# The closing RK4 steps of a fused kernel: which products TensorE sums itself, and where the base of stages 1 and 2 is made

### Which function is being tuned?

```python
def _mlp(y, W1, b1, W2, b2, W3, b3):
    h = jnp.tanh(y @ W1.T + b1)          # 128 -> 512
    h = jnp.tanh(h @ W2.T + b2)          # 512 -> 512
    return h @ W3.T + b3                 # 512 -> 128

def _rk4_step(y, dt, params):
    f = lambda z: _mlp(z, *params)
    k1 = f(y)
    k2 = f(y + dt / 2 * k1)
    k3 = f(y + dt / 2 * k2)
    k4 = f(y + dt * k3)
    return y + dt * (k1 + 2 * k2 + 2 * k3 + k4) / 6

y0 = x[:, 0]                             # 16 images x 128 channels
_, ys = jax.lax.scan(interval, y0, None, length=S - 1)   # 255 steps
```

### What does the change do?

In the plain steps the groups become {0, 1}, {2}, {3}: blocks 0 and 1 are summed by TensorE alone, so their H matmuls become separate h and l (40 matmuls a layer where there were 36), and VectorE reduces blocks 2 and 3 one by one. The order of the matmuls and the PSUM layout are new. VectorE no longer forms VS in stage 0; it writes XA, the whole base of stage 1, and GpSimd makes from it the half-precision pairs IA (stage 1) and IB (stage 2) and VS. The second layers of stages 1 and 2 then inject one joint base, four matmuls, in place of CI and UI, eight.

```diff
--- before.py
+++ after.py
@@ -81,13 +81,13 @@
 PT = SUB * B
 
 
-SPREAD, OFFSET, FULL_AT = 336, 176, B
-SPLIT = ((0,), (1, 2), (3,))
-SPLIT_OF = (0, 1, 1, 2)
+SPREAD, OFFSET, FULL_AT = 344, 0, 2 * B
+SPLIT = ((0, 1), (2,), (3,))
+SPLIT_OF = (0, 0, 1, 2)
 COPIES = 2
 SPLIT_ORDER = [(w[0], int(w[1]), int(w[2])) for w in (
-    "L03 L02 L00 L01 h00 L20 L12 L10 L22 h10 H02 L21 L11 L31 L32 h20 h30 H22 L30 l20 H21 H01 H12 H11 H31 H32 l10 "
-    "l00 l30 H33 H13 H23 L33 L23 H03 L13").split()]
+    "L11 L10 h00 L13 L00 h10 h11 h01 L01 L02 L12 h20 L21 L20 l10 l00 H12 l01 L32 h31 L30 h21 l11 l21 L31 H22 l20 "
+    "h30 H02 l30 l31 H32 L22 L03 H23 H33 H03 H13 L23 L33").split()]
 
 
 def build(nc, scores, x, wkq, wv, wr, bkq, bv, br, wg, w1, b1, w2, b2, ck, cb, r1, r2, r3, r3n, rb1, rb2, rb3, ident,
@@ -257,8 +257,8 @@
         def split_count(s, j, lay):
             return 8 * (s - S_PLAIN) + 2 * j + lay
 
-        SIXTEEN_AT = (OFFSET, TILE + 2 * B, TILE + 4 * B, 2 * TILE)
-        COPY_STRIDE = (4 * B, 4 * B, 4 * B, 2 * B)
+        SIXTEEN_AT = (0, SPREAD, TILE, 2 * TILE + 4 * B)
+        COPY_STRIDE = (4 * B, 4 * B, 2 * B, 2 * B)
 
         def flat(lay):
             return PSUM[:, 5 * lay:5 * lay + 3].rearrange("p k n -> p (k n)")
@@ -271,7 +271,12 @@
             return flat.rearrange("p (m x) -> p m x", m=MC)[:, :, 0:B]
 
         SPLIT_SUM, SPLIT_FULL = (tuple(spread(lay, OFFSET + c) for lay in range(2)) for c in (0, FULL_AT))
-        PAIRED = tuple((PS[5 * lay + 1][:, 2 * B:6 * B], PS[5 * lay + 2][:, 0:2 * B]) for lay in range(2))
+        PAIRED = tuple((PS[5 * lay + 1][:, 0:2 * B], PS[5 * lay + 2][:, 4 * B:6 * B]) for lay in range(2))
+
+        C0, C0_TWO_THIRDS, XA, XB, XT, ZERO = (SC[:, bass.ts(n, MC * B)] for n in range(6))
+        IA, IB = (SC[:, bass.ts(6 + n, MC * B)].bitcast(F16).rearrange("p (m c b) -> p m c b", m=MC, c=2) for n in range(2))
+
+        x_const, x_ah, x_al, x_t, x_b, x_bh, x_bl, x_v = (sem("x_" + k) for k in ("const", "ah", "al", "t", "b", "bh", "bl", "v"))
 
         o_s, o_tr, o_c, o_out = (sem("o_" + k) for k in ("s", "tr", "c", "out"))
         block = ctx.enter_context(nc.Block())
@@ -461,7 +466,31 @@
                 base_low(S_OUT + i)
                 store(S_OUT + i)
                 gp.wait_ge(o_tr, i + 1)
+            def form(a):
+                return a.rearrange("p (m b) -> p m b", m=MC)
+
+            g.memset(ZERO, 0.0)
+            g.tensor_scalar(C0, CW[:, :, :].rearrange("p m b -> p (m b)"), 3.0, None, ALU.mult)
+            g.tensor_scalar(C0_TWO_THIRDS, CW[:, :, :].rearrange("p m b -> p (m b)"), 2.0, None, ALU.mult).then_inc(x_const, 1)
+            gp.wait_ge(x_const, 1)
+
+            def bases(s):
+                n = s - S_PLAIN + 1
+                gp.wait_ge(rk_u, 4 * s + 1)
+                g.tensor_tensor(XB, XA, C0, ALU.add).then_inc(x_b, 1)
+                g.tensor_scalar(XT, XA, -1.0 / 3.0, None, ALU.mult).then_inc(x_t, 1)
+                g.tensor_tensor(IA[:, :, 0], form(XA), form(ZERO), ALU.add).then_inc(x_ah, 1)
+                gp.wait_ge(x_t, n)
+                g.tensor_tensor(VS[:, :], XT, C0_TWO_THIRDS, ALU.add).then_inc(x_v, 1)
+                gp.wait_ge(x_ah, n)
+                g.tensor_tensor(IA[:, :, 1], form(XA), IA[:, :, 0], ALU.subtract).then_inc(x_al, 1)
+                gp.wait_ge(x_b, n)
+                g.tensor_tensor(IB[:, :, 0], form(XB), form(ZERO), ALU.add).then_inc(x_bh, 1)
+                gp.wait_ge(x_bh, n)
+                g.tensor_tensor(IB[:, :, 1], form(XB), IB[:, :, 0], ALU.subtract).then_inc(x_bl, 1)
+
             with gp.Fori(S_PLAIN, STEPS) as s:
+                bases(s)
                 base_low(s)
                 store(s)
             gp.wait_ge(rk_y, STEPS + 1)
@@ -805,13 +834,13 @@
                 step(S_OUT + i, False, lambda slot, i=i: give(i, slot))
             def split_inject(lay, ident, what, start):
                 copies = COPIES if start else 1
-                mm(repeated(lay, 0, B, copies), ident[:, :], what[:, 0, 0].unsqueeze(1).to_broadcast([128, copies, B]),
-                   start=start, stop=False)
-                mm(SPLIT_SUM[lay][:, 0], ident[:, :], what[:, 0, 1], start=False, stop=False)
-                for m, last in ((1, 2), (3, 3)):
-                    width = 2 * B * (last - m + 1)
-                    all_of = what[:, m:last + 1].rearrange("p m c b -> p (m c b)").unsqueeze(1).to_broadcast([128, copies, width])
-                    mm(repeated(lay, m, width, copies), ident[:, :], all_of, start=start, stop=False)
+                rows = flat(lay)[:, 0:2 * SPREAD].rearrange("p (m x) -> p m x", m=2)[:, :, 0:copies * 4 * B]
+                mm(rows.rearrange("p m (w x) -> p w m x", w=copies)[:, :, :, 0:B], ident[:, :],
+                   what[:, 0:2, 0].unsqueeze(1).to_broadcast([128, copies, 2, B]), start=start, stop=False)
+                mm(SPLIT_SUM[lay][:, 0:2], ident[:, :], what[:, 0:2, 1], start=False, stop=False)
+                for m in (2, 3):
+                    both = what[:, m].rearrange("p c b -> p (c b)").unsqueeze(1).to_broadcast([128, copies, 2 * B])
+                    mm(repeated(lay, m, 2 * B, copies), ident[:, :], both, start=start, stop=False)
 
             def split_layer(s, j, lay, hi, lo, src, opening):
                 waited = set()
@@ -825,7 +854,7 @@
                             pe.wait_ge((sp_lo if low_half else sp_hi)[group], split_count(s, j, lay))
                     ends = all(SPLIT_OF[m] != SPLIT_OF[b] for _, _, b in SPLIT_ORDER[i + 1:])
                     if kind == "H":
-                        out = PAIRED[1 - lay][1] if m == 3 else PAIRED[1 - lay][0][:, bass.ts(m - 1, 2 * B)]
+                        out = PAIRED[1 - lay][m - 2]
                         t = mm(out, hi[:, k, m], src[:, k], start=False, stop=ends)
                     else:
                         copies = 1 if ends else COPIES
@@ -846,8 +875,12 @@
                         state_low()
                     if j < 3:
                         pe.wait_ge(rk_u, 4 * s + j + 1)
-                        split_inject(0, IDU, CI[:, COEF_OF[j]], True)
+                    if j == 0:
+                        split_inject(0, IDU, CI[:, 0], True)
                         split_inject(0, IDU, UI, False)
+                    elif j < 3:
+                        pe.wait_ge(x_al if j == 1 else x_bl, s - S_PLAIN + 1)
+                        split_inject(0, IDU, IA if j == 1 else IB, True)
                     else:
                         pe.wait_ge(rk_ai, s + 2)
                         pe.wait_ge(rk_u, 4 * s + 4)
@@ -1406,6 +1439,8 @@
             with dve.Fori(S_OUT, S_PLAIN) as s:
                 step(s, False)
 
+            dve.wait_ge(x_const, 1)
+
             def split_step(s, opening):
                 def rows(a):
                     return a.rearrange("p (m b) -> p m b", m=MC)
@@ -1442,11 +1477,11 @@
                             third = 1.0 / 3.0 / SCALE_U
                             if j == 0:
                                 TS(form(UI[:, :, 0]), sums, 1.0 / SCALE_U, None, ALU.mult).then_inc(rk_uh, 1)
-                                STT(form(VS[:, :]), sums, -third, form(CW[:, :, :].rearrange("p m b -> p (m b)")), ALU.mult, ALU.add)
+                                STT(form(XA), sums, 1.0 / SCALE_U, form(C0), ALU.mult, ALU.add)
                                 dve.wait_ge(rk_uh, 2 * s + 1)
                                 STT(form(UI[:, :, 1]), sums, 1.0 / SCALE_U, form(UI[:, :, 0]), ALU.mult, ALU.subtract).then_inc(rk_u, 1)
                             elif j == 1:
-                                dve.wait_ge(rk_u, 4 * s + 1)
+                                dve.wait_ge(x_v, s - S_PLAIN + 1)
                                 STT(rows(VS[:, :]), sums, third, rows(VS[:, :]), ALU.mult, ALU.add).then_inc(rk_u, 1)
                             elif j == 2:
                                 dve.wait_ge(rk_u, 4 * s + 2)
```

### Where does the old version spend its time?

The page is one execution under the profiler, slowest core; times in us unless marked ns, Lnnn a source line. Parts: engine busy times, 40 slices in busy tenths (PEclk is TensorE's granted clock), DMA queues, the critical chain, the costliest instruction groups (busy, mean ns, idle before and its releaser), DMA issues.

```text
span 2906.7 us, 204519 instructions
## 1 busy us (share of the span) xinstructions
PE 2819.5 (97%) x80498; PEld 2402.3 (83%) x80498; DVE 2399.9 (83%) x13418; ACT 1523.4 (52%) x10124; POOL 590.6 (20%) x903
## 2 busy tenths in 40 slices
PE   7789999999999999999999999999999999999999
PEld 3468888888888888888888887888889999999998
DVE  4668888888888888888888887888888888888888
ACT  5445555555555555555554444444445555555554
POOL 5023323323233233233232000111110000000000
PEclk8779999999999999999999999999999999999999
DMA  3000000000000000000000000000000000000000
GB/s 117 0 8 16 11 11 14 11 11 14 11 14 11 11 14 11 11 14 11 11 14 8 1 0 1 0 0 0 0 17 0 0 0 0 0 0 0 0 0 14
DMA packets 21982, 28.21 MB, mean 10 GB/s; under 512 B 4384, under 2 KB 12896, under 8 KB 21544
## 3 DMA queue, kind: packets, MB, share of 16 engines
q1 hardware_dynamic: 21928, 27.48, 3.1%
HBM read 25.24 MB, written 2.23 MB: 9 GB/s over the span
## 4 chain that ended last, share of the span: by engine, by line
PE 92%; DVE 4%; ACT 2%; issue 1%; SPq 0%; DMA 0%; DVEq 0%; ACTq 0%; POOLq 0%; POOL 0%
PE PSUM L646 22%; PE PSUM L652 20%; PE PSUM L833 14%; PE PSUM L707 12%; PE PSUM L829 6%; PE PSUM L637 5%; PE PSUM L814 3%; PE PSUM L808 1%; DVE PSUM L1334 1%; PE PSUM L744 1%; PE PSUM L673 1%; ACT HA L1017 1%; PE PSUM L677 1%; PE PSUM L714 1%; PE PSUM L810 1%
## 5 line engine op out<-in xcount | busy, mean ns | idle before, releaser
L1334 DVE TENSOR_REDUCE PSUM<-PSUM 128x32 f32<-128x64 f32 x2912 | 624.1, 232 | 98.9 <-PE PSUM L652 52.6
L646 PEld LDWEIGHTS PSUM<-HA,RL 128*128 128x128 f16 x11648 | 396.3, 96 | 205.6 <-ACT HA L1017 196.3
L1018 ACT ACTIVATE PSUM<-PSUM 128x32 f32<-128x32 f32 x2912 | 561.1, 194 | 0.0
L1017 ACT ACTIVATE HA<-PSUM 128x32 f16<-128x32 f32 x1456 | 289.0, 199 | 468.5 <-DVE PSUM L1334 468.4
L1017 ACT ACTIVATE HB<-PSUM 128x32 f16<-128x32 f32 x1456 | 289.2, 200 | 466.5 <-DVE PSUM L1334 466.5
L646 PE MATMUL PSUM<-HA,RL 128*128 128x16 f16 x11648 | 512.1, 170 | 15.2 <-ACT HA L1017 7.5
L646 PE MATMUL PSUM<-HB,RLU 128*128 128x16 f16 x11648 | 511.3, 170 | 4.7 <-ACT HB L1017 0.2
L652 PE MATMUL PSUM<-HA,RH 128*128 128x32 f16 x11648 | 465.6, 177 | 0.0
L652 PE MATMUL PSUM<-HB,RHU 128*128 128x32 f16 x11648 | 464.7, 177 | 0.0
L415 POOL TENSOR_TENSOR G<-G 128x512 f16<-128x512 f32 x256 | 296.8, 1159 | 683.2 <-ACT G L990 683.2
L646 PEld LDWEIGHTS PSUM<-HB,RLU 128*128 128x128 f16 x11648 | 393.8, 96 | 47.8 <-ACT HB L1017 2.4
(11 more groups left out here) (293 smaller groups left out, 6927.1 us busy)
## 6 DMA issues: line engine op xcount, KB each, us to landing
G<-scores SPq DMA_DIRECT2D x64, 256.0 KB, 3.1
N<-in_x SPq DMA_DIRECT2D x8, 256.0 KB, 5.0
NHL<-in_w SPq DMA_DIRECT2D x1, 2048.0 KB, 10.1
STF<-in_w SPq DMA_DIRECT2D x1, 2048.0 KB, 14.7
out<-W2HL SPq DMA_DIRECT2D x8, 256.0 KB, 2.4
G<-in_r SPq DMA_DIRECT2D x1, 1024.0 KB, 5.3
R1K<-in_r SPq DMA_DIRECT2D x1, 256.0 KB, 2.7
R3F<-in_r SPq DMA_DIRECT2D x1, 256.0 KB, 5.5
```

The source lines that it names most:

```text
L646: mm(out[m // 2][:, 2 * B * (m % 2):2 * B * (m % 2) + B], lo[:, k, m], src[:, k, 0], start=False, stop=False)
L1017: A(hi[:, 2 * h:2 * h + 2, 0], src, ACT.Tanh, scale=1.0 / scale).then_inc(rk_hi, 1)
L1018: A(full, src, ACT.Tanh, scale=1.0 / scale).then_inc(rk_f, 1)
L1334: v.tensor_reduce(bank[:, SUM:SUM + 2 * B].rearrange("p (m b) -> p m b", m=2), bank[:, 0:4 * B].rearrange("p (m c b) -> p m b c", m=2, c=2 ...
```

### What were the times without the change?

| | |
|---|---|
| median of 3 runs | 2910.18 us (2909.94 to 2912.01) |
| the profiled execution | 2908.54 us, span 2906.7 us |
| busy share of the span | PE 97%, PEld 83%, DVE 83%, ACT 52%, POOL 20% |
| mean granted TensorE clock | 0.978 |
| 2200 to 2600 us (plain steps) | PE 397.99, PEld 378.20, DVE 356.25, ACT 211.45, POOL 20.89 us busy; clock 1.00 |

### What did the forecast say?

The prediction took TensorE's path to alternate between a tanh latency loop (short intervals) and its own issue (long ones). 0.25 - 0.18 + 0.10 = 0.17 us a step, x 73 = 12 us, gave 2921 us; range 2899 to 2936 us.

### What happened to the run time?

The edit hardly moved the run time (-0.26%).

| | before | after |
|---|---|---|
| median of 11 runs, us | 2910.92 | 2903.66 |
| lowest to highest, us | 2909.5 to 2912.01 | 2900.79 to 2904.48 |
| ratio after/before | | 0.9974, 95% interval 0.9966 to 0.9982 |
| span of the profiled execution, us | 2906.7 | 2899.0 |

The kernel became 7.3 us faster (0.26%); 2921 us, slower, had been forecast. The measured time lies within the stated range of 2899 to 2936 us, on the side to which the forecast's sum did not point. The granted TensorE clock was 1.00 from 2200 to 2600 us in both.

What follows compares the result with a forecast made beforehand.

Steps and rivals of the forecast that it cites:

- TensorE issues a matmul each 0.025 us, so their number counts.: TensorE in the last 73 steps: a matmul issues each 0.025 us, so columns hardly count and the number of matmuls does.
- The short interval, from a second to a first layer, is the tanh loop, and goes to 1.24 us: Second layer to next first layer: closing matmul 31st of 40, not 29th of 36; 0.06 us more, four times a step, +0.25.
- The long intervals of stages 1 and 2 lose the wait for the second group and keep their number of matmuls: First to second layer, stages 1 and 2: matmul counts cancel, some 0.085 us of wait goes; -0.09 us, twice a step.
- Stages 0 and 3 wait for VectorE's operand and get 0.05 us longer each.: First to second layer, stages 0 and 3: injection waits for VectorE's last operand, which comes later; +0.05 us, twice a step.
- GpSimd's new work stays off the path.: GpSimd: seven small operations where there were two have more than a stage to be done in, adding nothing.
- The way to a faster kernel: TensorE's issue alone sets each layer, near 2888 us.: Rival: new order hides the tanh loop; 0.3 us off a step, near 2888 us; faster by over 0.2% had chance 0.25.

### Why the forecast of a slower kernel was wrong

**The main cause of the gain.** In the kernel before, a loop through VectorE and TensorE's own issue of the long intervals held nearly the same pace; the change shortens both, and neither half of it is worth anything alone. (An interval here is the time from a layer's first weight load to the next layer's; in stages 1 and 2 long ones, from a first to a second layer, and short ones alternate.) The loop: the matmul that closes the second group of output blocks, {1, 2}, stands 26th of 36. Its reduce, its tanh and the load of the next layer's sixth matmul follow in 0.75 us, and 20 matmuls of 0.0253 us close the loop: 1.26 us a layer. (One of the 20, the 18th of a layer, waits 0.02 us for the low half of the same group, which comes from the same reduce; which of the two halves binds, no run took apart.) With that closing matmul moved two places later, and nothing else changed, the kernel took 2934.3 us, 27 us more. The issue: a long interval has 48 matmuls (36 of the layer, 4 of the state, 8 to inject the base). It took 1.335 us, of which some 0.11 were waits for the second group, and the short one behind it, with 40 matmuls, 1.186: 2.52 us for two, what the loop asks. With the joint base alone the kernel took 2907.62 us against 2907.22 of the kernel before, run beside it, because the loop held: 1.260 and 1.260 us in place of 1.335 and 1.186. With the regrouping alone it took 2913.25 us, 6 us more, because TensorE had 52 matmuls in a long interval and needed 1.314 us. With both, TensorE has 48 there and no longer waits for the second group: 1.227 and 1.228 us, 2.455 for two, 0.066 less twice a step. The other four intervals give 0.03 us back, which leaves 0.104 us a step and 7.6 us over 73 steps.

**What the regrouping did to the loop.** The second group is now block 2 alone. It closes 33rd of 40 and is first needed 12th, 21 matmuls in place of 20, and its reduce writes 16 columns in place of 32:

```profile
L1469 DVE TENSOR_REDUCE PSUM<-PSUM 128x16 f32<-128x32 f32 x639 | 119.4, 199 | 33.2 <-PE PSUM L862 29.3
```

199 ns in place of 232. ScalarE's tanh of 16 columns takes 184 ns where that of 32 takes 198, and from the closing matmul's load to the load that needs the group the trace has 0.70 us where it had 0.75. So the loop turns in about 21 x 0.025 + 0.70 = 1.23 us. The tanh loop of group {0, 1} turns at the same pace, 30 x 0.025 + 0.48 = 1.23 us. With its last two matmuls two places later the kernel was some 15.5 us slower, so this loop does bind. In stages 1 and 2 of the kernel after, the tanh of each of the three groups ends 0.05 us before the load that needs it, as it does at the waits of the kernel before: none of the three has slack left. The Trainium skill, Perfetto Trace Analysis, section Optimizing Scalar/DVE Operations, says that where these engines aren't saturated but cause bubbles on others, "breaking up instructions may allow work to be completed sooner". The reduce shows how little that gives for the instruction itself: half the columns take 199 of 232 ns.

**The steps of the forecast, one by one.**

- *TensorE issues a matmul each 0.025 us, so their number counts.* Right for the matmuls of 16 to 64 columns, 0.025 to 0.028 us each. The one of 128 columns in the old injection took 0.055 us to the next; the new injections have none, which bears on the term of stages 0 and 3 below. The Trainium skill, TensorE: Matmul & The Clock Gate, under "Wait — 56ns, not 53.3ns?", has a floor of about 25 ns from start to start however few columns there are, and the traces agree: the four matmuls of UI, each of 32 columns after the change, start every 25 to 27 ns.
- *The short interval, from a second to a first layer, is the tanh loop, and goes to 1.24 us: 0.06 us more, four times, +0.25.* This is the step that failed. The new length was right (1.231, 1.228 and 1.228 us measured), but the rise was taken from a computed 1.17 us (28 x 0.025 + 0.46, which is 1.16), not from the 1.207, 1.186 and 1.186 found. What the computed length left out is the wait for the second group: it was taken to stand in the long intervals alone, and the traces have 0.01 to 0.03 us of it before the sixth matmul of the short ones too and 0.02 before the 18th. The regrouping takes it away there as well. Three intervals rose by 0.108 us together, not by 0.19. The fourth crosses the end of the step and didn't rise; it fell by 0.014, where 0.06 had been put on. There the next injection waits for VectorE's last sum:

```profile
2508.05 0.22 DVE L1507 TENSOR_TENSOR PSUM<-PSUM,FS 128x64 f32<-128x64 f32 x1
...
2508.36 0.12 PEld L862 LDWEIGHTS PSUM<-HB,RLU 128*128 128x128 f16 x2
...
2508.55 0.10 PEld L838 LDWEIGHTS PSUM<-CI,IDV 128*128 128x128 bf16 x1
```

  From the end of that sum (2508.27) to the injection it is 0.28 us here; on the mean 0.28 us before the change and after it, and 0.275 to 0.293 in all the kernels run, while the time from TensorE's last load of the layer to the injection went from 0.24 to 0.17 us. So the four more matmuls of that layer fell into a wait. Why it is 0.28 there, and 0.05 at the waits inside a step, wasn't tried; the branch back of TensorE's loop lies in it.
- *The long intervals of stages 1 and 2 lose the wait for the second group and keep their number of matmuls: -0.09, twice.* Right in kind, a little small: 1.335 became 1.227 in both, -0.22 together in place of -0.18. What was not seen is the loop through VectorE: with the second group as it was, the next interval gives all of it back, as the kernel with the joint base alone showed (1.260 and 1.260 us in place of 1.335 and 1.186).
- *Stages 0 and 3 wait for VectorE's operand and get 0.05 us longer each.* The wait was right: from the layer's first load to the injection it went from 1.061 to 1.093 us in stage 0 and from 1.081 to 1.118 in stage 3. The term was mis-sized in part because the injection behind it became shorter, 0.233 us before, 0.207 after: its first half had matmuls of 32, 16, 128 and 64 columns, now of 64, 32, 64 and 64. Stage 0 is also a mean of two kinds of steps. In two of three it rose as forecast, 1.243 to 1.289 us; in the third, where VectorE's loop of three steps branches back, it fell from 1.396 to 1.321. With the regrouping alone these were 1.279 and 1.321, with the joint base alone 1.245 and 1.395, so it is the regrouping that hides the branch. Together the two stages got +0.017 in place of +0.10.
- *GpSimd's new work stays off the path.* Right, though it is nine operations a step, seven of them new, and not seven in all. Its last operation for stage 1 ran from 2501.19 to 2501.51, and the injection that reads it loaded at 2502.27; the last one for stage 2 ended at 2501.90, a layer and more ahead. The kernel with the joint base alone, which has all this GpSimd work, ran as fast as the kernel without it, so it costs nothing to be seen on VectorE either.
- *The way to a faster kernel: TensorE's issue alone sets each layer, near 2888 us.* It didn't come. The kernel is faster because the waits for the second group went, but the tanh loop still sets five of the eight intervals. (The 1.15 us of its short interval was added up wrongly: 40 x 0.025 + 0.13 is 1.13.)

The terms put together: 0.08 us too much on the three short intervals, 0.08 on the one across the end of the step, 0.08 on stages 0 and 3, 0.04 too little taken off stages 1 and 2. These some 0.27 us a step turn a forecast +0.17 into the measured -0.10.

### What carries over to other kernels?

When a short and a long interval alternate, add them up before explaining either: a sum that stays the same whatever lies in the two (here 2.52 us, with a reduce every 1.26 us) is a loop through another engine, and work taken out of one interval comes back as a wait in the other. Count each such loop as the places between the instruction that closes a group and the one that first needs it, plus the measured hand-over; moving one matmul by two places, with no other change, tests it (here 27 us). Look at single steps before you take a mean: stage 0 had a third of its steps 0.15 us longer than the others. And take a difference from the measured time before, not from a computed one; a term of 0.06 us met 292 times isn't small.

### What did the runs show of the hardware that was not expected?

One PSUM reduce of half the columns (32 to 16 written per partition) took 199 ns in place of 232, and two of them in a row 0.37 to 0.38 us together, so they start about 0.18 us apart. GpSimd went from 21 to 103 us busy in 400 us and VectorE's reduces grew no slower (232 and 199 ns with GpSimd's work alone, as before it; of VectorE's other instructions one kind went from 214 to 219 ns). At the branch back of TensorE's loop the next matmul follows the VectorE write that it waits for by 0.28 us, in all kernels, against 0.05 us elsewhere. At the branch back of VectorE's loop the next reduce starts 0.19 us after the instruction before it, against 0.03 us in the two steps of three that have no branch (kernel before). That the branches themselves cause this wasn't tried.
